# Decay sums of a linear-attention layer: the matrix of masked log decays replaced by a broadcast stationary operand and a bias

**Profiler page.** One profiled execution on the slowest core, in us unless ns is written; L12 is line 12 of the kernel. 1 busy time (PEld: TensorE's weight loads), 2 busy tenths in 40 slices (PEclk: granted clock), 3 DMA queues, 4 the chain that ended last, 5 costly groups with the idle time before them and its releaser, 6 DMA issues.

```text
span 1762.9 us, 29017 instructions
## 1 busy us (share of the span) xinstructions
PE 1525.1 (87%) x9783; PEld 798.3 (45%) x9845; DVE 1307.6 (74%) x2158; ACT 760.5 (43%) x1550; POOL 891.6 (51%) x1088
## 2 busy tenths in 40 slices
PE   2788989899998999979888998989999899898965
PEld 1345444454544545444443544445454454544532
DVE  3678777687767868677786877869786787868764
ACT  2344443453534444343543544344453444434441
POOL 2427364373726637354562737447372664736352
PEclk9999999899999999999998999999999999999987
DMA  8826354353544636344462635536354463634311
GB/s 215 184 47 124 84 95 107 72 118 84 99 98 84 124 69 119 80 96 103 84 129 58 117 84 96 114 76 115 84 102 95 84 124 70 121 81 95 72 25 33
DMA packets 405638, 170.23 MB, mean 97 GB/s; under 512 B 380608, under 2 KB 380672, under 8 KB 405504
## 3 DMA queue, kind: packets, MB, share of 16 engines
q1 hardware_dynamic: 390088, 118.07, 35.8%
q0 software_dynamic: 15360, 50.34, 11.2%
q10 hardware_dynamic: 56, 0.00, 0.0%
HBM read 59.29 MB, written 16.78 MB: 43 GB/s over the span
## 4 chain that ended last, share of the span: by engine, by line
DVE 35%; PE 27%; issue 14%; ACT 11%; POOL 6%; DMA 5%; SPq 1%; DVEq 0%; POOLq 0%; ACTq 0%
DVE cs L939 6%; PE mma L225 4%; PE mma L227 4%; PE mma L226 4%; DMA catT<-cs 4%; DVE qk L981 4%; POOL cat L396 3%; PE mmb L225 3%; DVE qT L986 3%; PE mmb L227 2%; PE mmb L226 2%; DVE bst L949 2%; DVE kT L986 2%; DVE kd L1143 2%; DVE xn L1043 2%
## 5 line engine op out<-in xcount | busy, mean ns | idle before, releaser
L225 PE MATMUL mma<-wt,catT 128*128 128x512 f16 x768 | 307.2, 400 | 55.8 <-DMA catT<-cs 44.5
L226 PE MATMUL mma<-wt,catT 128*128 128x512 f16 x768 | 305.8, 398 | 0.0
L227 PE MATMUL mma<-wt,catT 128*128 128x512 f16 x768 | 304.8, 397 | 0.0
L441 POOL TENSOR_TENSOR lda<-before,ldp 128x1024 f16<-128x1024 f16 x64 | 140.7, 2228 | 287.0 <-DVE ldp L1005 287.0
L939 DVE SCALAR_TENSOR_TENSOR cs<-cat,cs 128x512 f16<-128x512 f32 x192 | 212.3, 1106 | 35.6 <-ACT cs L789 35.6
L396 POOL DMA_INDIRECT cat<-n_L_tok_ngram_table_dram,idx_now x128 | 135.6, 1060 | 34.2 <-issue 31.8
L225 PEld LDWEIGHTS mma<-wt,catT 128*128 128x128 f16 x768 | 78.2, 102 | 148.8 <-issue 47.1
L875 ACT ACTIVATE ointer<-oxb,ex 128x128 f32<-128x128 f32 x224 | 63.8, 367 | 145.9 <-PE sco L227 145.9
L227 PEld LDWEIGHTS mma<-wt,catT 128*128 128x128 f16 x768 | 78.3, 102 | 100.8 <-issue 17.9
L789 ACT ACTIVATE cs<-cat 128x512 f16<-128x512 f32 x192 | 116.0, 618 | 6.7 <-DMA cat<-n_L_tok_ngram_table_dram,idx_now 3.8
L226 PEld LDWEIGHTS mma<-wt,catT 128*128 128x128 f16 x768 | 78.3, 102 | 83.1 <-issue 14.2
(11 more groups left out here) (255 smaller groups left out, 4469.6 us busy)
## 6 DMA issues: line engine op xcount, KB each, us to landing
out_dram<-obuf SPq DMA_DIRECT2D x64, 256.0 KB, 2.1
catT<-cs SPq DMA_TRANSPOSE x192
ktok<-in_L_tok_W_dram SPq DMA_DIRECT2D x8, 256.0 KB, 6.0
cat<-n_L_tok_ngram_table_dram,idx_now POOLq DMA_INDIRECT x128, 4.3
ktok<-kT SPq DMA_TRANSPOSE x128, 2.5
vs<-in_L_tok_W_dram SPq DMA_DIRECT2D x4, 256.0 KB, 7.7
cat<-L_tok_unigram_table_dram,idx_now POOLq DMA_INDIRECT x64, 4.4
vs<-in_L_attn_Wv_dram SPq DMA_DIRECT2D x4, 256.0 KB, 6.6
```

The source lines that it names most:

```text
L225: nc.tensor.matmul(mm, act_hi, w_hi_, start=first, stop=False)
L226: nc.tensor.matmul(mm, act_hi, w_lo_, start=False, stop=False)
L227: return nc.tensor.matmul(mm, act_lo, w_hi_, start=False, stop=last)
L441: pool.tensor_tensor(lda[:, t, :, :], before[:, :].unsqueeze(1).to_broadcast([P, 2 * H, P]), ldp[:, t, :, :].rearrange("p h g -> p (h g)") ...
```

**Starting point.**

| what | value |
|---|---|
| time, median of 3 | 1761.35 us |
| span of the profiled execution | 1762.9 us |
| TensorE matmul busy | 1525.1 us (87%) |
| VectorE busy | 1307.6 us (74%) |
| ScalarE busy | 760.5 us (43%) |
| GpSimd busy | 891.6 us (51%) |
| GpSimd `lda` product (L441), 64 times | 140.7 us, 2228 ns each |
| GpSimd's idle time before it, until VectorE's `ldp` | 287.0 us |
| decay matmuls (L640), 512 times | 43.2 us |
| TensorE's idle time before them | 64.1 us |
| chain that ended last, by engine | DVE 35%, PE 27%, issue 14%, ACT 11%, POOL 6%, DMA 5% |

**Reference program.**

```python
cum = jnp.cumsum(ldc, axis=2)
tot = cum[:, :, -1, :]
Lh = cum.transpose(0, 1, 3, 2)
decay = jnp.exp(Lh[..., :, None] - Lh[..., None, :])
mask = jnp.tril(jnp.ones((C, C), bool))
scores = jnp.einsum('bmihe,bmjhe->bmhij', qc, kc) * decay
scores = jnp.where(mask, scores, 0.0)
o_intra = jnp.einsum('bmhij,bmjhe->bmihe', scores, vc)
...
o = jnp.einsum('bihe,bhef->bihf', q_c * jnp.exp(cum_c)[..., None], S)
kd = k_c * jnp.exp(tot_c[:, None, :] - cum_c)[..., None]
```

**Patch.** Before, for each head, `lda[k, j] = ld[k]` where `k > j` and 0 elsewhere, so that `lda^T · upto` is the difference of two running sums, `cum[i] - cum[j]`. Now the stationary operand is the log decay of the tile itself, read with a stride of zero as 128 equal columns: the matmul gives `cum[i]` in every row `j`. The column term `-cum[j]` is one number for each partition and head: VectorE makes `ncum` from the sums it already has, once for each group, and ScalarE adds it as the bias of the exponential. As a bias is one number for each partition, the exponential of a tile, one instruction over 512 columns before, is four of 128. The entries above the diagonal are set to zero by `affine_select`, as before.

```diff
-                pool.wait_ge(ldp_ok, macros(b, c0))
-                for t in range(TM):
-                    pool.tensor_tensor(
-                        lda[:, t, :, :], before[:, :].unsqueeze(1).to_broadcast([P, 2 * H, P]),
-                        ldp[:, t, :, :].rearrange("p h g -> p (h g)").unsqueeze(2).to_broadcast([P, 2 * H, P]),
-                        ALU.mult).then_inc(lda_ok, 1)
+                pool.wait_ge(ncum_ok, macros(b, c0))
...
                 for h in range(H):
                     for g in range(2):
-                        last = nc.tensor.matmul(dcs[:, h * P:(h + 1) * P], lda[:, c % TM, 2 * h + g, :], upto[:, :],
+                        last = nc.tensor.matmul(dcs[:, h * P:(h + 1) * P], ldp[:, c % TM, h, g:g + 1].to_broadcast([P, P]), upto[:, :],
                                                 start=g == 0, stop=g == 1)
...
             def tile_scores(b, c, nxt, first):
 
-                pe.wait_ge(lda_ok, tiles(b, c))
                 if not first:
...
                     act.wait_ge(dc_mm, tiles(b, c))
-                    copy(dec[:, :, :].rearrange("p h i -> p (h i)"), dcs[:, :], ACT.Exp, scale=1.0 / SP).then_inc(dec_exp, 1)
+                    act.wait_ge(ncum_ok, macros(b, c))
+                    for h in range(H):
+                        last = copy(dec[:, h, :], dcs[:, h * P:(h + 1) * P], ACT.Exp, bias=ncum[:, t, h:h + 1], scale=1.0 / SP)
+                    last.then_inc(dec_exp, 1)
...
                 V.tensor_tensor(ct[:, 2, :, :], ct[:, 1, :, :], ct[:, 0, :, :], ALU.subtract).then_inc(ct_ok, 1)
+                V.tensor_scalar(ncum[:, :, :], ct[:, 0, :, :], -1.0 / SP, None, ALU.mult).then_inc(ncum_ok, 1)
```

More of the change, by code:

```diff
@@ L70, in lm_tower_kernel @@
         ident = sb("ident", [P, P])
-        before = sb("before", [P, P], f16)
         upto = sb("upto", [P, P], f16)
@@ L108, in lm_tower_kernel @@
         ex = sb("ex", [P, 3, TM, H])
-        lda = sb("lda", [P, TM, 2 * H, P], f16)
+        ncum = sb("ncum", [P, TM, H])
         dec = sb("dec", [P, H, P])
@@ L151, in lm_tower_kernel @@
         ld_ok, ldp_hi, ldp_ok, cum_mm, ct_sums, ct_ok, ex_ok = map(sem, "ld_ok ldp_hi ldp_ok cum_mm ct_sums ct_ok ex_ok".split())
-        lda_ok, sc_mm, dc_mm, ktok_ok, dec_exp, dec_ok, p32_ok = map(sem, "lda_ok sc_mm dc_mm ktok_ok dec_exp dec_ok p32_ok".split())
+        ncum_ok, sc_mm, dc_mm, ktok_ok, dec_exp, dec_ok, p32_ok = map(sem, "ncum_ok sc_mm dc_mm ktok_ok dec_exp dec_ok p32_ok".split())
         p_hi, p_lo, k_sum, kd32_ok, kd_hi, kd_lo, stdec_ok, st32_ok = map(sem, "p_hi p_lo k_sum kd32_ok kd_hi kd_lo stdec_ok st32_ok".split())
@@ L373, in _ @@
             pool.memset(ident[:, :], 0.0).then_inc(const_set, 1)
-            pool.memset(before[:, :], 1.0).then_inc(const_set, 1)
             pool.memset(upto[:, :], 1.0).then_inc(const_set, 1)
@@ L379, in _ @@
             pool.memset(one_c[:, :], 1.0).then_inc(const_set, 1)
-            pool.wait_ge(const_set, 7)
-            for m, op, mul, step in ((ident, ALU.not_equal, 1, -1), (before, ALU.is_gt, 1, -1), (upto, ALU.is_ge, -1, 1)):
+            pool.wait_ge(const_set, 6)
+            for m, op, mul, step in ((ident, ALU.not_equal, 1, -1), (upto, ALU.is_ge, -1, 1)):
                 pool.affine_select(out=m[:, :], in_=m[:, :], compare_op=op, fill=1.0 if op == ALU.not_equal else 0.0, base=0,
@@ L725, in a_phase @@
                         tok_matmul(b, n, 2)
-            pe.wait_ge(const_ok, 3)
+            pe.wait_ge(const_ok, 2)
             pe.wait_ge(hash_step, 2)
```

**Outcome.** Faster: a run takes 3.8% less time than it did.

The changed kernel takes 1694.67 us, the median of four runs (1694.28 to 1697.23), against 1761.65 us before (1757.92 to 1764.74). The ratio is 0.9623, with a 95% interval of 0.9605 to 0.9641: it is faster by 67 us. In the profiled executions the span fell from 1762.9 to 1695.5 us.

A forecast was written before the change was run, and what follows sets the result against it. It took TensorE to be held up by VectorE, whose splits GpSimd's products stretch. From 1761 us it took 64 for the removal, added 18 for exponentials and 3 for the copy: 1718 us, 8 times in 10 between 1688 and 1740.

The forecast's parts named there:

- mechanism: GpSimd's four products stretch VectorE's splits beside them, and TensorE then stands idle before the decay matmuls, waiting for VectorE.
- the removal: Taking the `lda` product away: 40 us from middle groups and 24 us from turns of the loop, 64 us gained.
- the exponentials: On ScalarE, four of 128 columns for one of 512: 36 us over 64 tiles, half counted, 18 us lost.
- the 3 us for the scaled copy of the sums: The added scaled copy was to cost 16 times 0.2 us, 3 us.
- That `lda`'s own consumer is not what waited for it: At the end the product's own consumer does not wait for it; the product acts through VectorE.
- VectorE's loss of 5.9 us a group: Two pairs of stretched splits under the four products, 2 x (1.25 + 1.69) us, in each of 16 groups.
- Its three terms: Middle group: TensorE's idle 2.6 us, a 1.1 us `silu` wait, 1 to 2 us of half-clock matmuls; some 5 us.
- The step that failed at the turn: Where the loop turns, nearly 5 us of TensorE's wait after VectorE's release, with no releaser shown, was taken to stay.
- the sum for a turn: At each turn of the loop 2.5 to 3.5 us come back, 8 times, 24 us.
- The price of one tile: Four exponentials at 1.14 us on ScalarE against one at 0.58: 0.56 us more for each of 64 tiles.
- so was the place: In tiles 1 to 3 of a group the exponential sits ahead of the mean square and `oT` split, on the chain.
- The broadcast stationary operand: The stationary operand read by broadcast should load as the old one does.

**Why the prediction was right, and where its terms were off.**

The prediction was 1718 us (1688 to 1740), the measured time 1694.67 us. Direction and mechanism were right. Three terms were off, all towards too small a gain: the removal brought 74 us and not 64, the exponentials cost about 5.5 and not 18, and the 3 us for the scaled copy of the sums were not seen.

**The main cause.** The products of GpSimd stretched VectorE's instructions at the place where TensorE waited for VectorE. With the products put back there, their result read and waited for by nobody, the changed kernel took 1764.01 us (ratio 1.001, 0.9996 to 1.0024): the whole gain went. With products of the same size, made of constants, moved to a stretch in which VectorE has slack it took 1693.85 us, and in an earlier stretch, ahead of a v split that TensorE waits for, 1751.22 us.

**That `lda`'s own consumer is not what waited for it** was right, though the trace before books 47.8 us of idle time of the weight loads on `lda`: in the kernel that made the product and had no wait for it, TensorE's idle time ahead of the decay matmuls was all there (40.5 us for `qk` and 20.3 for `obuf`, against 33.1 and 21.1).

**VectorE's loss of 5.9 us a group** (two `cs` splits and two of k and q under 8.79 us of products) was right as a size, though it took both `cs` splits at 1.93 us and the second took 1.78: 16 x 5.9 is 94 us, and VectorE's busy time fell by 85 us with the new scaled copy, 16 times 0.17 us, in it. The Trainium skill, in "SBUF — State Buffer", section "Who interferes with whom", says that VectorE and GpSimd share one pair of SBUF ports, held by one of them for a whole instruction; that a VectorE instruction with two SBUF inputs contends for it with a GpSimd instruction that reads SBUF; and that one with at most one SBUF input, outside the two-port modes, does not. This case's traces agree: under the products `kT<-qk,kT`, with both inputs in SBUF, took 2.38 us for 0.69, while `qk<-th,mmb`, with one of them in PSUM, took 0.67, and a `TENSOR_REDUCE` 0.69. The same section counts `tensor_scalar` among those that can enter a two-port mode, and the early products did stretch two such instructions, from 0.54 to 2.08 us and from 0.43 to 1.90.

**The gain of 64 us from the removal** came out at 74 (the product gone and one exponential kept: 1689.62 us, ratio 0.9582, 0.9546 to 0.9618). The prediction gave middle groups of the loop body 5 us each and turns 2.5 to 3.5, eight of each. The traces have seven of each, six of them turns. In the trace of that run each middle group is 7.1 us shorter than before and each group ahead of a turn 2.5; in that of the whole change, with the exponentials in it, 5.8 and 2.8. So what was set too low is the middle group. Its three terms are there: TensorE's idle 2.6 us ahead of the decay matmuls, a wait for `silu` behind them, and matmuls at half clock. One such group: the first three lines are from before, the last two from after (in the lines of windows: from, to; busy us and instructions of PE, PEld, DVE, ACT, POOL; granted clock; DMA share; GB/s):

```profile
857.72 0.39 PE L225 MATMUL mma<-wt,catT 128*128 128x512 f16 x1 [1.13 <-DVE qk L981]
...
856.00:860.00 4.00, 2.87 (x15) 1.35 (x16) 2.75 (x6) 1.95 (x5) 0.00 (x0) 0.77 0.19 70
860.00:864.00 4.00, 4.00 (x26) 1.97 (x25) 3.79 (x6) 2.03 (x5) 1.91 (x2) 0.81 0.00 0
...
822.00:826.00 4.00, 4.00 (x35) 2.27 (x33) 3.11 (x5) 2.78 (x7) 0.64 (x1) 1.00 0.69 124
826.00:830.00 4.00, 3.63 (x35) 2.31 (x34) 4.00 (x5) 1.78 (x3) 2.68 (x2) 1.00 0.35 66
```

Before, all seven middle groups have such a gap for `silu` (0.72 to 1.13 us) and ran at 1.2 GHz for a part of what follows the idle time; after, none has either. The clock is so a part of the gain, by way of the idle time: the mean granted clock of the profiled executions rose from 0.956 to 0.971.

**The step that failed at the turn** was that nearly 5 us of TensorE's idle time there would stay. TensorE's gap ahead of the decay matmuls fell from 7.18 to 1.72 us at one turn, and the `q_phase` ahead of a turn became 4.6 us shorter. What did stay is the time between VectorE's release and the decay matmuls. TensorE may leave the phase at the end of this instruction of VectorE, at 750.73 us before and 715.43 after:

```profile
749.99 0.74 DVE L1054 SCALAR_TENSOR_TENSOR obuf<-dcs,ab,hbuf 128x512 f32<-128x512 f32 x1
...
714.68 0.75 DVE L1050 SCALAR_TENSOR_TENSOR obuf<-dcs,ab,hbuf 128x512 f32<-128x512 f32 x1
```

The decay matmuls started 4.82 and 4.34 us behind it (over the six turns 3.7 to 4.8 us before and 4.2 to 4.6 after, and only 0.25 us in the middle of the body before). Before, TensorE had nothing left to do in that time; after, VectorE is so early that 2.6 us of it lie under the matmuls of the last q block. In the kernel with the products in VectorE's slack it was 4.3 to 4.5 us too, with 2.0 to 2.2 us of them idle. So the time at the turn seems to run from the release and to lie under matmuls where there are any. What it consists of no run isolates; a wait for `lda` it is not, as the kernel that made the product with no such wait had idle gaps of 6.5 to 7.0 us there.

The `a_phase` behind the turn then gave 1.8 us back, and this is the chain of waits after, at one turn (start us, us, what):

```profile
716.62 2.70 SPq L285
...
719.45 0.05 issue
719.50 1.23 SPq L263
720.73 0.05 issue
...
720.93 3.24 DMA out_dram<-obuf
...
724.34 0.06 DVEq L1245
724.40 2.73 issue
727.13 0.07 DVEq L1245
...
727.25 0.70 DVE ksum L1079
```

Before it turns around, VectorE waits for the stores of `obuf`. The last store is issued by SyncE behind its queue of transposes (L285 those of `kT`, L263 those of `cs`), lands at 724.2 us, and VectorE's own turn takes 2.7 us more. VectorE is through with its last `q_phase` instruction at 720.8 us and starts again at 727.25, 6.46 us later; before the change that gap was 2.70 us, as the last store had landed by then (over the six turns 3.2 to 6.5 us after, 2.5 to 2.7 before). TensorE, which is ahead now, waits for what VectorE makes:

```profile
PE dcs L224 <- POOL kd L452: 17.6, 6, 4.5
PE dcs L633 <- issue: 10.6, 6, 2.0
```

The turn shown is the longest of these waits (4.5 us; at the others none to 4.4). The clock follows it: around that wait (windows as above) it fell to half, to 1.2 GHz, with 4.5 us without a matmul.

```profile
727.00:731.00 4.00, 0.19 (x3) 0.20 (x4) 3.71 (x5) 1.72 (x3) 1.55 (x2) 0.77 0.09 18
731.00:736.00 5.00, 4.99 (x30) 3.14 (x29) 2.96 (x4) 1.38 (x4) 4.22 (x4) 0.50 0.71 141
```

So the sum for a turn was about right (2.5 to 2.8 us), by another way than forecast, which is luck: a larger gain on TensorE, and a new wait on VectorE that takes part of it.

**The cost of the exponentials, forecast at 18 us**, was the term mis-sized most. Cut in four with a bias, in the kernel before, they cost 5.5 us (ratio 1.0031, 1.0008 to 1.0054); cut in four without a bias nothing (1.0001, 0.998 to 1.0022). The kernel with the product back and unread, which has the four exponentials and the scaled copy in it as well, took 1764.01 us (ratio 1.001), so if the product costs there what it cost before, all the new work costs at most 0.24%, about 4 us. The price of one tile was right (0.54 us more on ScalarE, 35 us over 64 tiles), and so was the place: VectorE's waits for the `oT` split behind them grew by 14.5 us (43.0 to 57.5). The step that was wrong is that half of the price would reach the kernel's time because the chain of waits passes through this place in some tiles. Why only some 5.5 of 35 us arrive stays open. The scaled copy of the sums takes 0.17 us a group and lies behind `obuf`, which releases TensorE; its 3 us were not seen.

**The broadcast stationary operand**, 128 equal columns read with a stride of zero, loads like the stored one, as forecast: 98 ns for a weight load and 219 ns for a matmul (medians), both before and after.

**What to carry to other kernels.**

When instructions of VectorE are two or three times as long in one stretch as elsewhere, look at what GpSimd runs there, and then at who waits for VectorE just behind. GpSimd's work can be removed, or just as well moved to where VectorE has slack: with the same products under the first k blocks the kernel was as fast as without them. A longer instruction at a place that the chain of waits passes through need not cost its length: here 35 us of longer exponentials cost 5.5. The chain shows where to look, and one run of that piece alone gives the price. And an engine that is released earlier can hide under its queued work what stood bare before, as at this loop's turn, until it meets the next wait of another engine.

**What the runs showed of the hardware that was not expected.**

Four exponentials of 128 columns took 0.76 us together without a bias operand and 1.12 us with a bias read for each partition; one such instruction took 277 ns without and 363 ns with it (medians), so the operand adds 86 ns. The Trainium skill, in "ScalarE: Activation LUTs", section "What ACT_TABLE_LOAD costs", gives about 93 ns for each such operand; the trace agrees within some 10%.

The stretched VectorE instructions look held rather than slowed: in the trace before, the second, third and fourth product of one group start at 846.98, 849.28 and 851.58 us, and the splits beside them end at 847.57, 849.87 and 852.17, each 0.59 us after. The first product, which began ahead of the first split, took 1.89 us, the three behind it 2.34 each.
